# Masking the scores of a softmax maximum on VectorE, and moving two PSUM copies to ScalarE

**Trace summary.** How to read it: one execution, slowest core, us unless ns; L and a number is a source line. 1 busy time by engine, 2 the same in 40 slices (tenths; PEclk the granted TensorE clock), 3 DMA queues, 4 the chain that set the end, 5 groups by cost and what they waited for, 6 DMA issues and landing times.

```text
span 540.7 us, 8266 instructions
## 1 busy us (share of the span) xinstructions
PE 414.6 (77%) x2728; PEld 270.4 (50%) x2728; DVE 340.0 (63%) x817; ACT 179.0 (33%) x415; POOL 146.9 (27%) x149
## 2 busy tenths in 40 slices
PE   3977889128999299999999996588577666666794
PEld 2633457015666166666666655344343444444562
DVE  4567848304566055665563324785776899999935
ACT  2242420003444134444445552122134444444310
POOL 2237100100000000000000006700560677777674
PEclk9997899658999599999999999587699999999998
DMA  8973766650113401111111105391121233444264
GB/s 292 432 320 133 158 165 133 127 120 32 51 40 81 91 32 48 41 44 50 50 42 53 50 30 184 89 404 53 58 98 39 68 97 100 108 108 103 74 180 142
DMA packets 53827, 61.10 MB, mean 113 GB/s; under 512 B 21505, under 2 KB 49538, under 8 KB 53026
## 3 DMA queue, kind: packets, MB, share of 16 engines
q1 hardware_dynamic: 49577, 51.26, 32.0%
q0 software_dynamic: 3072, 8.39, 4.7%
q10 hardware_dynamic: 1136, 0.92, 0.6%
HBM read 39.51 MB, written 20.84 MB: 112 GB/s over the span
## 4 chain that ended last, share of the span: by engine, by line
PE 45%; DVE 16%; DMA 12%; POOL 11%; issue 9%; ACT 3%; SPq 3%; ACTq 1%; POOLq 0%; DVEq 0%
PE ps L1325 7%; PE ps L1340 6%; PE ps L1248 5%; POOL stack L546 5%; PE ps L1425 4%; DMA xg<-xg_scratch 4%; PE ps L1408 4%; PE ps L1274 4%; POOL big L573 3%; DMA k_parts<-xg 3%; PE ps L1407 3%; DVE xnb L1197 2%; DMA xnb<-nmT 2%; DVE dots L1191 2%; PE ps L1374 2%
## 5 line engine op out<-in xcount | busy, mean ns | idle before, releaser
L546 POOL DMA_INDIRECT stack<-yg_scratch,slot x32 | 31.0, 970 | 239.5 <-DMA yg_scratch<-yb 230.7
L1325 PE MATMUL ps<-wreg,xgT 128*128 x256 | 80.6, 439 | 0.6 <-ACT xgT L792 0.6
L945 DVE COPY xgT<-ps 128x256 f32<-128x256 f32 x32 | 13.6, 424 | 92.2 <-PE ps L1325 91.4
L1340 PE MATMUL ps<-wreg,hT 88*128 (+1 forms) x192 | 55.8, 400 | 2.0 <-ACT hT L787 0.5
L573 POOL TENSOR_TENSOR big<-wreg 128x384 f32<-128x384 f32 x32 | 41.2, 1290 | 37.6 <-DVE dots L1191 20.9
L1325 PEld LDWEIGHTS ps<-wreg,xgT 128*128 128x128 f32 x256 | 45.1, 196 | 10.2 <-issue 2.3
L539 POOL DMA_INDIRECT xg_scratch<-xnb,slot x32 | 33.5, 1047 | 49.4 <-DVE slot L901 40.2
L1332 PE MATMUL ps<-const,hh 128*88 128x128 f32 (+1 forms) x96 | 22.9, 294 | 27.7 <-DVE hh L956 27.2
L1318 PE MATMUL ps<-const,xg 128*128 128x128 f32 x128 | 25.5, 282 | 22.7 <-issue 17.9
L1274 PE MATMUL ps<-xnb,front 128*128 128x512 f32 (+1 forms) x80 | 38.0, 625 | 2.5 <-DVE wreg L933 2.5
L1010 DVE TENSOR_REDUCE nm<-ps 128x4 f32<-128x1024 f32 x32 | 38.9, 1217 | 0.4 <-PE ps L1381 0.4
(11 more groups left out here) (186 smaller groups left out, 819.9 us busy)
## 6 DMA issues: line engine op xcount, KB each, us to landing
xg<-xg_scratch SPq DMA_DIRECT2D x64, 128.0 KB, 2.2
yg_scratch<-yb SPq DMA_DIRECT2D x64, 128.0 KB, 1.7
wreg<-in_w_in SPq DMA_DIRECT2D x1, 5632.0 KB
xg_scratch<-yb SPq DMA_DIRECT2D x1, 4096.0 KB, 19.1
wreg<-in_w_in SPq DMA_DIRECT2D x1, 4096.0 KB, 12.4
wreg<-in_w_out SPq DMA_DIRECT2D x1, 2816.0 KB
stack<-q_parts SPq DMA_DIRECT2D x6, 384.0 KB
wreg<-in_w_out SPq DMA_DIRECT2D x1, 2048.0 KB, 16.9
```

Source lines behind the costliest of these rows:

```text
L546: nc.gpsimd.indirect_dma_start(out=results[:, i, k, :], out_offset=None, in_=yg_dram[l], in_offset=bass.IndirectOffsetOnAxis(ap=slot[l][:, ...
L1325: last = mm(bank(1, 2 * width), xgT[:, c, :], w_in[l][:, bass.ds(e, 1), c, :].rearrange("p e n -> p (e n)"), start=c == 0, stop=c == DC - 1)
L1340: last = mm(bank(3, D), hT[0:kp, k, :], w_out[l][:, bass.ds(e, 1), k, :].rearrange("p e n -> p (e n)"), start=k == 0, stop=k == kc - 1)
```

**Old kernel.**

| what | before |
|---|---|
| median of 3 runs | 540.45 us (536.06 to 549.89) |
| the profiled execution's own time | 542.45 us |
| its span in the trace | 540.7 us |
| TensorE matmul (PE) busy | 414.6 us, 77% |
| VectorE (DVE) busy | 340.0 us, 63% |
| ScalarE (ACT) busy | 179.0 us, 33% |
| GpSimd (POOL) busy | 146.9 us, 27% |

**Reference program.**

```python
q, k = rope((x @ Wq) as 32 heads of 8), rope((x @ Wk) as 8 heads of 8)
scores = einsum('bhqd,bhkd->bhqk', q, repeat(k, 4)) / sqrt(8)
scores = where(causal, scores, -max)
out = softmax(scores) @ v                     # attention of layer 0
...
h = silu(t @ w1[e].T) * (t @ w3[e].T)         # expert e of layer 0
y = y + (h @ w2[e].T) * w_e                   # weighted by the router
```

**Modification.** The causal mask of the diagonal tiles is no longer added by a matmul of the identity with `maskq`. VectorE adds it in float32 while it takes the maximum, in one operation for each head and tile that writes the masked scores back to PSUM. In the second tile the unmasked bank 6 is reduced first, and its maximum is the start value of the fused operations on bank 5. The maxima are no longer negated by the reduction, but when they are split. The copies of the turned rows (`xgT`) and of the turned hidden values (`hT`) go from VectorE to ScalarE, ahead of the tanh of the block.

```diff
@@ -135,7 +135,6 @@
         identb = sb("identb", [P, P], BF16)
         upperb = sb("upperb", [P, P], BF16)
         onesb = sb("onesb", [P, P], BF16)
-        maskq = sb("maskq", [P, P], BF16)
         maskk = sb("maskk", [P, P], BF16)
         x = sb("x", [P, NT, D])
 
@@ -709,6 +708,10 @@
 
             def step0(b):
                 def body(s, g, k, turn):
+                    if later(s, 1):
+                        hidden0(s - 1)
+                    if follows(s, 1):
+                        rows0(s + 1)
                     gated(0, s, I0)
                     if opens(g, b):
                         maxima(b)
@@ -718,9 +721,22 @@
                     weigh(s, k)
                 return body
 
+            def rows0(j):
+                act.wait_ge(blk_T[0], j + 1)
+                if later(j, 1):
+
+                    act.wait_ge(blk_H[0], j)
+                activate(xgT[:], bank(0, D).rearrange("p (c t) -> p c t", c=DC), ACT.Copy).then_inc(blk_xT[0], 1)
+
+            def hidden0(j):
+                act.wait_ge(blk_HT[0], j + 1)
+                activate(hT[0:K0, 0:KC0, :], bank(2, KC0 * P, K0).rearrange("p (k t) -> p k t", k=KC0), ACT.Copy).then_inc(blk_hT[0], 1)
+
             maxima(0)
+            rows0(0)
             for b in range(B):
                 batch_steps(act, b, step0(b))
+            hidden0(NBLK - 1)
             drawn(NBLK - 1)
             result(0, NBLK - 1, RING[0] - 1, NBLK // RING[0] - 1)
 
@@ -819,7 +835,7 @@
             V.memset(one16[:], 1.0)
             V.memset(ones_row[:], 1.0)
             dve.wait_ge(const_in, 16)
-            for dst, c in ((identb, C_ID), (upperb, C_UP), (maskq, C_MQ), (maskk, C_MK)):
+            for dst, c in ((identb, C_ID), (upperb, C_UP), (maskk, C_MK)):
                 last = V.tensor_copy(dst[:], const[:, c:c + P])
             last.then_inc(consts_ready, 1)
 
@@ -937,13 +953,6 @@
                 dve.wait_ge(sh_y, i + 1)
                 V.tensor_tensor(x[:, i, :], x[:, i, :], bank(2 + i % 2, D), ALU.add).then_inc(sh_added, 1)
 
-            def rows(j):
-                dve.wait_ge(blk_T[0], j + 1)
-                if later(j, 1):
-
-                    dve.wait_ge(blk_H[0], j)
-                V.tensor_copy(xgT[:], bank(0, D).rearrange("p (c t) -> p c t", c=DC)).then_inc(blk_xT[0], 1)
-
             def gated(l, j, width):
                 dve.wait_ge(blk_sil[l], j + 1)
                 gate_up = bank(1, 2 * width)
@@ -954,10 +963,6 @@
                     V.scalar_tensor_tensor(hh[:, 0:width], sil[:], 0.5, gate_up[:, width:], ALU.mult, ALU.mult).then_inc(blk_h[l], 1)
                 else:
                     V.tensor_tensor(hh[:, 0:width], sil[:, 0:width], gate_up[:, width:], ALU.mult).then_inc(blk_h[l], 1)
-
-            def hidden(j):
-                dve.wait_ge(blk_HT[0], j + 1)
-                V.tensor_copy(hT[0:K0, 0:KC0, :], bank(2, KC0 * P, K0).rearrange("p (k t) -> p k t", k=KC0)).then_inc(blk_hT[0], 1)
 
             for h in range(2):
                 tiles = range(h * NT // 2, (h + 1) * NT // 2)
@@ -1004,11 +1009,22 @@
 
 
                 dve.wait_ge(max_done, n * 2 + 1)
-                V.tensor_reduce(nm[:, 0, bass.ds(g * R0, R0)], bank(4).rearrange("p (h k) -> p h k", h=R0), AX.X, ALU.max, negate=True)\
-                    .then_inc(max_read, 1)
+                mask = const[:, C_MQ:C_MQ + P]
+                for h in range(R0):
+                    at = g * R0 + h
+                    scores = bank(4)[:, h * P:(h + 1) * P]
+                    last = V.tensor_tensor_reduce(out=scores, in0=scores, in1=mask, scale=1.0, scalar=BIG,
+                                                  op0=ALU.add, op1=ALU.max, accum_out=nm[:, 0, at:at + 1])
+                last.then_inc(max_read, 1)
                 dve.wait_ge(max_done, n * 2 + 2)
-                V.tensor_reduce(nm[:, 1, bass.ds(g * R0, R0)], ps[:, 5:7, :].rearrange("p n (h k) -> p h n k", h=R0), AX.XY, ALU.max,
-                                negate=True).then_inc(max_read, 1)
+                done.add(V.tensor_reduce(nm[:, 1, g * R0:(g + 1) * R0], bank(6).rearrange("p (h k) -> p h k", h=R0), AX.X, ALU.max))
+                done.settle()
+                for h in range(R0):
+                    at = g * R0 + h
+                    scores = bank(5)[:, h * P:(h + 1) * P]
+                    last = V.tensor_tensor_reduce(out=scores, in0=scores, in1=mask, scale=1.0, scalar=nm[:, 1, at:at + 1],
+                                                  op0=ALU.add, op1=ALU.max, accum_out=nm[:, 1, at:at + 1])
+                last.then_inc(max_read, 1)
 
             def maxima(b):
 
@@ -1016,11 +1032,11 @@
                 if b:
                     dve.wait_ge(nmT_done, b)
                 for pt in range(PARTS):
-                    part = V.tensor_copy(nmp[:, :, pt, :], nm[:])
+                    part = V.tensor_scalar(nmp[:, :, pt, :], nm[:], -1.0, None, ALU.mult)
                     if pt < PARTS - 1:
                         done.add(part)
                         done.settle()
-                        done.add(V.tensor_tensor(nm[:], nm[:], nmp[:, :, pt, :], ALU.subtract))
+                        done.add(V.tensor_tensor(nm[:], nm[:], nmp[:, :, pt, :], ALU.add))
                         done.settle()
                 part.then_inc(nm_ready, 1)
 
@@ -1058,10 +1074,6 @@
 
             def step0(b):
                 def body(s, g, k, turn):
-                    if later(s, 1):
-                        hidden(s - 1)
-                    if follows(s, 1):
-                        rows(s + 1)
                     gated(0, s, I0)
                     if b + 1 < B:
                         greatest(s + G0, g)
@@ -1070,12 +1082,10 @@
                     values(b, s, g, k)
                 return body
 
-            rows(0)
             for b in range(B):
                 batch_steps(dve, b, step0(b))
                 if b + 1 < B:
                     maxima(b + 1)
-            hidden(NBLK - 1)
             normalise(NBLK - 1)
 
             def add_attention(l, i):
@@ -1371,10 +1381,8 @@
 
                         pe.wait_ge(exp_done, (n - G0) * 2 + (t - 1))
                     for h in range(R0):
-                        mm(bank(4 + t)[:, h * P:(h + 1) * P], q[0:STACK, bass.ds(g * R0 + h, 1), t * P:(t + 1) * P].rearrange("p h q -> p (h q)"),
-                           k[0:STACK, bass.ds(g, 1), t * P:(t + 1) * P].rearrange("p g k -> p (g k)"), start=h == 0, stop=False)
-                    last = mm(bank(4 + t).rearrange("p (h k) -> p h k", h=R0), identb[:], maskq[:].unsqueeze(1).broadcast_to([P, R0, P]),
-                              start=False, stop=True)
+                        last = mm(bank(4 + t)[:, h * P:(h + 1) * P], q[0:STACK, bass.ds(g * R0 + h, 1), t * P:(t + 1) * P].rearrange("p h q -> p (h q)"),
+                           k[0:STACK, bass.ds(g, 1), t * P:(t + 1) * P].rearrange("p g k -> p (g k)"), start=True, stop=True)
                     if t == 0:
                         last.then_inc(max_done, 1)
                 for h in range(R0):
```

**Predicted.** The prediction took TensorE to bound layer 0's expert loop, with score matmuls stalling on VectorE's later release of bank 5. Adding 17 us over 24 steps and 2 for the eight earlier tiles gave 559 us, range 543 to 577.

**After the run.** Slower: a run takes 3.9% more time than it did.

With the change the kernel takes 562.53 us (median of 4 runs, 556.63 to 566.13) against 541.23 us before (median of 4, 536.06 to 549.89). The ratio is 1.039 with a 95% interval of 1.025 to 1.053, so the kernel became slower.

What follows compares the result with a forecast made beforehand.

Steps and rivals of the forecast that it cites:

- TensorE saves 0.44 us a step: In the expert loop's steps, two mask matmuls leave TensorE at a pitch of 0.22 us each, saving 0.44 us a step.
- The fused operations follow each other at 0.25 us: In VectorE's maxima pass, eight fused operations on 128 elements take 0.25 us each; the whole pass takes 2.7 us.
- The copy ahead of the tanh delays VectorE by 0.38 us: In the loop's steps, the copy of the rows on ScalarE precedes the tanh that feeds VectorE and costs 0.38 us.
- The release comes 1.27 us later: In the loop's steps, VectorE releases bank 5 later by 0.9 us for its longer pass plus 0.38 for the copy.
- The release of bank 5 had 0.58 us to spare: Before the change, VectorE's reading ended at 243.01 and the score matmuls began at 243.59, leaving 0.58 us.
- A stall of 1.13 us, and +0.69 us a step: In each of 24 loop steps, TensorE stalls 1.13 us on bank 5 and saves 0.44, a net +0.69 us.
- +17 us over 24 steps: Layer 0's expert loop grows 17 us, from +0.69 us in each of the 24 steps that compute maxima scores.
- The eight tiles ahead of the loop add 0.3 us each, 2 in all: Ahead of the loop, VectorE does the same maxima work on eight tiles, adding perhaps 0.3 us each, +2 us.
- The way to the other side: In the loop, fused operations at about 0.15 us leave hardly a stall, keeping most of TensorE's saving: about 535 us.
- The sum of 19 us: Over the whole kernel: +17 us from 24 loop steps and +2 us from the eight tiles ahead of the loop.

**Why the prediction was right, and where its terms were off.**

The main cause of the slower kernel is that VectorE's pass over the scores, 1.8 us in a step before, takes 2.9 us with the fused operations and starts 0.28 us later behind the copy on ScalarE, so that PSUM bank 5 is released after TensorE wants it. TensorE then waited on that release for 17.6 us in 21 waits over the loop, where it had waited once, for 0.4 us, before, and the loop grew from 206.1 to 222.9 us. The longer pass is what makes the stall: alone, with the copies left on VectorE, it gave 12.9 us in 22 waits, and the copies alone gave one wait of 0.5 us.

The loop's 16.8 us can be put together from runs. Without any mask in the maxima's pass, and all else as before, the loop took 197.3 us: TensorE's saving is 8.8 us. With the fused operations in place of the two reductions, and the copies still on VectorE, it took 212.9 us: they cost 15.6. Moving the copies to ScalarE on top of that makes it 222.9: 10.0 more. And -8.8 + 15.6 + 10.0 = 16.8. The last term is not all a later release. In the 18 regular steps (those with the maxima's pass, without the first two of each sequence of eight) the loop grew by 12.9 us with the whole change, by 7.7 with the mask moved and the copies left (TensorE's saving counted in), and by nothing with the copies alone. So the copies add 5.2 us there, 0.29 us a step, which is about the 0.28 us by which VectorE starts later: a later start costs nothing while the release has time to spare, and its full length once that is gone. In the rest of the loop the whole change cost 3.9 us, the copies alone 4.0 us, and the mask's move alone took 0.9 us off.

Point by point:

- **TensorE saves 0.44 us a step.** Right in the regular steps: with the mask matmuls taken out alone, 5.9 and 6.05 us became 5.45 to 5.67 us, 0.43 less on average. Over the whole loop it was 8.8 us and not 24 x 0.44 = 10.6.
- **The fused operations follow each other at 0.25 us.** Right in bank 4 (0.25 us, 0.21 for the first pair), slightly short in bank 5 (0.27 us). The whole pass, with the reduction between, takes 2.90 us from the first fused operation to the release, against the 2.7 forecast. The Trainium skill, in "VectorE: DVE Perf Modes", section "Two Vector instructions with no wait between them", says that an operation which also writes out its accumulator is two instructions; the trace agrees, with an accumulator read beside every one of the 96 fused operations in either bank. In "Vector Engine (DVE) Microarchitecture Reference", section "Measured stream behaviour on trn2", the Trainium skill gives 1.0417 ns per column and about 75 ns per instruction, which makes an estimate of 0.21 us for 128 columns; the measured 0.25 and 0.27 us are above it, and they decide.
- **The copy ahead of the tanh delays VectorE by 0.38 us.** Too much: from the end of `up` (the first expert matmuls) to VectorE's first product behind the tanh it took 0.44 us before and 0.72 after, 0.28 more. The tanh itself started 0.35 us later; VectorE made up 0.07 of it, since its own copy of the rows, which the prediction took to cost nothing, no longer stood in front of that product.
- **The release comes 1.27 us later.** It comes 1.38 us later, counted from the start of `up` (4.22 and 5.60 us). The two parts of the forecast, 0.9 and 0.38, add up to 1.28, a rounding.
- **The release of bank 5 had 0.58 us to spare.** Mis-sized. The timeline row of the score matmuls, from which this was read, stands for two matmuls: the first goes to bank 4, and only the second, 0.22 us later, needs bank 5. So 0.80 us were to spare.
- **A stall of 1.13 us, and +0.69 us a step.** The two errors, a release 0.11 us later and 0.22 us more to spare, nearly cancel: the stall measured 1.08 us, and the regular step went from 5.97 us on average to 6.66 in most cases, +0.69. That these two met is luck.
- **+17 us over 24 steps.** The loop grew by 16.8 us, but only 12.9 of them came from steps that grew in this way, the 18 regular ones. The first two steps of the three sequences gave 2.3 us, the steps of the last sequence 0.3, and 1.3 came after the last `up`, where the copy of the hidden rows stands behind ScalarE's exponentials and TensorE waits 1.5 us for it. The prediction priced the moved copies by the delay ahead of the tanh only. So the size of the total is luck in part, though the mechanism was the one forecast.
- **The eight tiles ahead of the loop add 0.3 us each, 2 in all.** Mis-sized: a tile went from 2.60 to 3.41 us, 0.81 more and 6.5 in all. But the loop started only 3.0 us later, since the turning of the second block's rows, which stands ahead of it on TensorE, waits for a DMA: TensorE sat idle there for 17.9 us before and 12.0 us after. With those tiles as before, the loop started 3.3 us earlier and the kernel took 558.4 us. The start was also 2.1 us later than before in the kernel with only the copies moved, whose tiles are as before. So the share of the tiles in the 3.0 us is not exact.
- **The way to the other side**, fused operations at a pitch of 0.15 us, did not come: 0.25 us is the pitch.

The sum of 19 us, 559 us in all, met a measured 562.5 us, 21.3 more than the median before, and a span that grew by 19.4 us. The range of 543 to 577 us held it.

One thing stayed open: with only the copies moved the kernel took 551.1 us, a ratio of 1.017 to the kernel before (1.003 to 1.030), of which its loop explains 4.0 us and a later start of the loop 2.1. The rest, 2.7 us in its trace, came after the loop, at a lower granted clock, and no run here tells whether moving the copies caused it. With the whole change, which moves the same copies, what follows the loop took 215.7 us against 216.1 before.

**What to carry to other kernels.**

Work that is taken from the engine that bounds a loop helps only as far as the engine that takes it over still releases the shared buffers in time: add up that engine's chain, from what starts it to the release, against the moment the buffer is wanted again. Splitting one reduction of 512 elements, followed by the next after 0.60 us, into four masking ones of 128 made it 0.96 us here, and over both banks that came to more than the matmuls that it spared: 1.1 us a step on VectorE against 0.44 on TensorE. No run tells how much of it is the number of operations and how much the mask. Before reading a slack from a timeline row, see whether the row stands for several instructions, and which of them waits.

**What the runs showed of the hardware beyond what was expected.**

A fused add-and-maximum with an accumulator shows as two rows, 0.32 to 0.36 us and 0.14 us on average, yet follows its neighbour at 0.25 to 0.27 us. In the kernel with only the copies moved, TensorE's granted clock was 0.86 in the last 4.7 us of the loop, in which it fell, and 0.50, half of full speed, in the 4.3 us after it. The kernel after, with as much idle time at the end of its loop, kept 1.00. TensorE was busy 2.61 of those 4.7 us, and in the kernel after 2.36 of the last 4.4 us. Each is one profiled execution.
